# Moving the transfers of the row maxima from SyncE's DMA queue to ScalarE's, in an attention and mixture-of-adapters layer

### Which function is being tuned?

```python
q, k = _apply_rope(q, cos, sin), _apply_rope(k, cos, sin)
scores = jnp.einsum('bhqd,bhkd->bhqk', q, k) * scale
scores = jnp.where(causal, scores, jnp.finfo(scores.dtype).min)
attn = _softmax(scores)                      # subtracts the row maximum
out = jnp.einsum('bhqk,bhkd->bhqd', attn, v)
x = _layernorm(x + out @ w_o.T)
x = _layernorm(x + base(x) + moe(x))
```

### What was edited?

The four transfers per pair of units, one for each part and each block of 128 tokens, become two, one for each part. For this the maxima are stored with the token block as the innermost index, so that a part is one contiguous row of `q_aug`. The two are issued by ScalarE, on its own queue, in the step in which SyncE issued the four, behind the exponentials and the copy of the attention output of that step. The two waits on their arrival count 32 instead of 64 per pair.

```diff
-        neg_max = sb("neg_max", [P, 2, NT, GROUP * R], F32)
+        neg_max = sb("neg_max", [P, 2, GROUP * R, NT], F32)
...
-            def fill_max(b, k):
-                n = GROUPS * b + k
-                sp.wait_ge(turn_free, nth(("max", b, k), TURN) + 1)
-                for c in range(2):
-                    for t in range(NT):
-                        sp.dma_start(q_aug[b % 2][ROWS + c:ROWS + c + 1, GROUP * R * k:GROUP * R * (k + 1), t * P:(t + 1) * P],
-                                     m_part[c][t * GROUP * R:(t + 1) * GROUP * R, :]).then_inc(max_in[n % 2], 16)
...
-                for kind, b, t in tasks(j):
-                    if kind == "max":
-                        fill_max(b, t)
...
-                    pe.wait_ge(max_in[n % 2], 64 * (n // 2 + 1))
+                    pe.wait_ge(max_in[n % 2], 32 * (n // 2 + 1))
...
-                pe.transpose(turn_ps[0:NT * GROUP * R, 0:P], neg_max[:, (GROUPS * b + k) % 2, :, :].rearrange("p t h -> p (t h)"),
+                pe.transpose(turn_ps[0:NT * GROUP * R, 0:P], neg_max[:, (GROUPS * b + k) % 2, :, :].rearrange("p h t -> p (h t)"),
...
+            def fill_max(b, k):
+                n = GROUPS * b + k
+                act.wait_ge(turn_free, nth(("max", b, k), TURN) + 1)
+                for c in range(2):
+                    act.dma_start(q_aug[b % 2][ROWS + c:ROWS + c + 1, GROUP * R * k:GROUP * R * (k + 1), :],
+                                 m_part[c][:, :]).then_inc(max_in[n % 2], 16)
...
                     if 0 <= j - LAG_PV < UNITS and (j - LAG_PV) % 2:
                         attn_high((j - LAG_PV) // 2)
+                for kind, b, t in turns(j, False):
+                    if kind == "max":
+                        fill_max(b, t)
                 for kind, b, t in dense_of(j - 2):
                     if kind == "qkv":
                         split_second(b, t)
...
-                dve.tensor_reduce(neg_max[:, n % 2, t, at:at + heads],
+                dve.tensor_reduce(neg_max[:, n % 2, at:at + heads, t],
...
-                    dve.wait_ge(max_in[(n - 1) % 2], 64 * ((n - 1) // 2 + 1))
+                    dve.wait_ge(max_in[(n - 1) % 2], 32 * ((n - 1) // 2 + 1))
```

### What did one profiled run look like?

How to read it: one execution, slowest core, us unless ns; L and a number is a source line. 1 busy time by engine, 2 the same in 40 slices (tenths; PEclk the granted TensorE clock), 3 DMA queues, 4 the chain that set the end, 5 groups by cost and what they waited for, 6 DMA issues and landing times.

```text
span 317.3 us, 6755 instructions
## 1 busy us (share of the span) xinstructions
PE 262.5 (83%) x2800; PEld 206.2 (65%) x2800; DVE 179.3 (57%) x317; ACT 118.5 (37%) x211; POOL 123.5 (39%) x191
## 2 busy tenths in 40 slices
PE   7872419999959979759998999999899999798590
PEld 7772318878727868536886666778576667577470
DVE  7365005876627675436666686865867762564403
ACT  4344102474244453343443433434234345214202
POOL 4023104555526545274842334453223374235002
PEclk9795756999968999968999999999999999999978
DMA  7303992019961019910000995000201001000001
GB/s 265 134 0 51 118 166 80 1 70 147 127 182 35 2 26 123 118 54 3 2 3 2 128 115 142 3 4 2 67 3 68 3 3 69 2 33 33 2 0 66
DMA packets 13230, 19.46 MB, mean 61 GB/s; under 512 B 2448, under 2 KB 5520, under 8 KB 13200
## 3 DMA queue, kind: packets, MB, share of 16 engines
q1 hardware_dynamic: 13200, 19.03, 33.0%
HBM read 8.93 MB, written 2.10 MB: 35 GB/s over the span
## 4 chain that ended last, share of the span: by engine, by line
PE 54%; DVE 14%; DMA 11%; SPq 10%; ACT 5%; issue 4%; POOL 1%; POOLq 0%; DVEq 0%; ACTq 0%
PE o_ps L427 11%; PE acc L294 7%; PE acc L295 6%; PE acc L296 6%; DMA q_aug<-m_part 6%; PE score L382 5%; SPq L236 4%; DVE o_inv L746 4%; DMA k_aug<-part 4%; SPq L239 3%; PE score L385 3%; PE st_a L404 3%; PE acc L466 3%; DMA x_tok<-in_wqkv 2%; SPq L247 2%
## 5 line engine op out<-in xcount | busy, mean ns | idle before, releaser
L729 DVE TENSOR_REDUCE neg_max<-score 128x2 f32<-128x512 f32 (+1 forms) x96 | 63.6, 681 | 56.8 <-PE score L385 56.8
L382 PE MATMUL score<-k_aug,q_aug 96*128 96x128 bf16 (+1 forms) x256 | 46.3, 258 | 12.7 <-DMA k_aug<-part 11.7
L961 POOL TENSOR_SCALAR_AFFINE_SELECT prob<-prob 128x512 f32<-128x512 f32 x64 | 40.4, 656 | 31.0 <-ACT prob L555 30.9
L385 PE MATMUL score<-mask_b,ident_b 128*128 128x128 bf16 x256 | 44.2, 228 | 0.0
L382 PEld LDWEIGHTS score<-k_aug,q_aug 96*128 96x128 bf16 x256 | 26.2, 103 | 22.1 <-DMA k_aug<-part 12.0
L427 PE MATMUL o_ps<-prob,v_pad 128*32 128x128 f32 (+1 forms) x512 | 35.0, 343 | 6.5 <-DVE attn L749 6.2
L555 ACT ACTIVATE prob<-st_a 128x1024 f32<-128x1024 f32 x32 | 32.6, 1018 | 8.0 <-PE st_a L404 7.4
L427 PE MATMUL o_ps<-prob,one_pad 128*32 128x128 f32 (+1 forms) x512 | 34.5, 338 | 0.0
L294 PE MATMUL acc<-xT_hi,wq_hi 128*128 128x256 f32 x68 | 22.4, 329 | 10.9 <-DVE xT_lo L696 9.3
L967 POOL TENSOR_TENSOR aT_lo<-attn,aT_hi 128x256 fp32r<-128x256 f32 x16 | 11.8, 739 | 49.5 <-ACT aT_hi L565 49.5
L565 ACT ACTIVATE aT_hi<-attn 128x256 fp32r<-128x256 f32 x16 | 6.7, 417 | 63.0 <-DVE attn L749 62.9
(11 more groups left out here) (173 smaller groups left out, 588.0 us busy)
## 6 DMA issues: line engine op xcount, KB each, us to landing
q_aug<-part SPq DMA_DIRECT2D x24, 256.0 KB, 8.4
xT_raw<-in_xT SPq DMA_DIRECT2D x4, 512.0 KB, 6.6
x_tok<-in_x SPq DMA_DIRECT2D x4, 512.0 KB, 7.3
out<-raw SPq DMA_DIRECT2D x8, 256.0 KB, 2.0
k_aug<-part SPq DMA_DIRECT2D x24, 64.0 KB, 7.8
raw<-in_wqkv SPq DMA_DIRECT2D x3, 384.0 KB, 5.8
raw<-in_wo SPq DMA_DIRECT2D x4, 256.0 KB, 11.7
q_aug<-m_part SPq DMA_DIRECT2D x64, 2.0 KB
```

Source lines behind the costliest of these rows:

```text
L382: pe.matmul(score[use % 2][:, i * width:(i + 1) * width], q[0:ROWS, R * g + r, t * P:(t + 1) * P], k[0:ROWS, g, 0:width], start=True, stop ...
L385: last = pe.matmul(score[use % 2][:, (i + 1) * width - P:(i + 1) * width], ident_b[:, :], mask_b[:, :], start=False, stop=True)
L729: dve.tensor_reduce(neg_max[:, n % 2, t, at:at + heads], score[use % 2][:, :].rearrange("p (h k) -> p h k", h=heads), AX.X, ALU.max, negat ...
L961: pool.affine_select(out=v, in_=v, compare_op=ALU.is_ge, fill=0.0, base=0, pattern=[[0, R], [1, P]], channel_multiplier=-1).then_inc(maske ...
```

### What were the times without the change?

| what | value |
|---|---|
| time, median of 3 runs | 317.95 us (317.5 to 319.35) |
| profiled execution, its own time | 319.03 us |
| span of its profile | 317.3 us |
| mean granted TensorE clock | 0.927 |
| TensorE busy | 262.5 us (83%) |
| VectorE busy | 179.3 us (57%) |
| GpSimd busy | 123.5 us (39%) |
| ScalarE busy | 118.5 us (37%) |
| chain that ended last, DMA / SPq share | 11% / 10% |
| q_aug<-m_part transfers | 64 of 2.0 KB |

### What was predicted before the run?

TensorE sets the pace, standing still twice for maxima queued behind the fill. Gains (1.96 - 1.34) + (2.85 - 1.34) = 2.13 us off 317.95 gave 315.8 us, range 312.8 to 319.0.

### What happened to the run time?

Slower: a run takes 1.8% more time than it did.

The changed kernel took 324.59 us (median, 321.24 to 325.43) against 317.73 us for the kernel before on the same chip: 1.0177 times as long, with a 95% interval of 1.0121 to 1.0233. Measured a second time, beside other kernels, it took 325.4 us, 1.0232 times (1.0142 to 1.0323). It is slower by about 2%.

What follows compares the result with a forecast made beforehand.

Steps and rivals of the forecast that it cites:

- The change takes the maxima off that queue, so TensorE can run the transposed scores while the fill is still in flight.: Row maxima leave SyncE's queue, where they follow twelve fill transfers; TensorE runs st_a, 1.03 us, twice, before the fill lands.
- the whole gain: At TensorE's two standstills: 0.93 + 1.03 = 1.96 us and 1.82 + 1.03 = 2.85 us, before subtracting ScalarE's delay.
- The bound of the gain at the second standstill: Before unit 12's transposed scores: unit 16's scores, next on TensorE, need the fill, limiting the gain to 2.85 us.
- In steady state ScalarE has room for it.: ScalarE can take two issues, 1.34 us per pair of units, except before a fill, where copies run back to back.
- 1.34 us of delay: Two issues on ScalarE at 0.67 us each make each fill start 1.34 us later, subtracted at both standstills.
- The strongest way to the other side: Maxima wait in DMA engines behind fill data, landing about 1 us later in each place; about 320 us; slower 0.20.
- the two standstills: TensorE waits 4.14 and 4.35 us for row maxima before the transposed scores of units 4 and 12.

Runs made afterwards that it cites:

- Small fills: Fill transfers for the third and fourth sequence cut to 2 rows of 16: kernel before 311.21 us (0.9747 times), changed kernel 319.93 us (0.9972 times).

### Why was the prediction wrong?

The prediction was 315.8 us (312.8 to 319.0); the changed kernel took 324.59 us, and 325.4 us in a second measurement.

**The main cause** of the loss is the place of the two issues in ScalarE's step: behind the copy of the attention output, which waits for VectorE. With only these two statements exchanged, so that the same two transfers go out on the same queue ahead of that copy, the kernel took 317.27 us, 0.9967 times the kernel before (0.9919 to 1.0014). The place costs in two ways. The maxima are issued some 2.8 us after they are ready (split at 79.73 us, issued from 82.49 us on), and ScalarE's issuing delays the copies behind it. But even ahead of that copy the change gained nothing beyond the noise, because of the next point.

**"The change takes the maxima off that queue, so TensorE can run the transposed scores while the fill is still in flight."** This is the step that failed first; it carried the whole gain, 1.96 us at TensorE's first long wait (before the transposed scores of unit 4) and 2.85 us at the second. A queue of their own did not carry the maxima past the fill's data. In the changed kernel they landed 10 us after the issue and 1.2 us after the fill (93.13 against 91.91 us), and the wait at unit 4 grew from 4.14 to 5.39 us; the median of all their transfers from issue to landing was 1.8 us. At the second place the wait fell from 4.35 to 2.23 us, but not for the reason given: there too the maxima landed behind the fill, by 1.5 us (141.10 against 139.59 us), and TensorE had less to wait because it came to this place 5.2 us later (138.87 instead of 133.70 us), the maxima only 3.05 us later. What did shorten the wait was to issue the maxima ahead of some of the fill, on SyncE's queue: at unit 4 to 1.80 us with two of the twelve transfers held back behind them (313.61 us in all). By the Trainium skill ("DMA: Bandwidth & Descriptors", section "Issuing engines are not separate DMA queues") transfers from ScalarE and SyncE run on the same DMA engines, and issuing from both saves only the time to issue. The trace agrees: the maxima had a queue without other work and still took 10 us.

**The bound of the gain at the second standstill** was put in the wrong step. The prediction named units 12 and 16; the wait at 138.05 us is that of unit 10, in the step that also takes the scores of unit 14. Those belong to a sequence that is long filled, so the fill did not bound the gain there by way of the scores. By the trace ScalarE stood in the way, which blocks in the step before on the same fill (5.32 us) with the copy of the fourth sequence's queries; no run shows that bound by itself.

**"In steady state ScalarE has room for it."** On average it has (37% busy), but not behind the copy of the attention output, where the next copies are the ones others wait for. The prediction counted 1.34 us of delay, and only on the start of the fills. That term was about right: counted from the same unit, the first of these fills started 1.30 us later and the second 0.90 us. What it left out is the copy of the next input, xT_hi, which stands shortly behind the issues and which VectorE and TensorE need. Ahead of the second fill the issues left ScalarE idle 0.79 us; TensorE waited 0.9 us longer (2.56 us) for what VectorE makes from that copy, and then ran at a granted clock of 0.68 instead of 1.00 from 119.40 to 124.20 us. Between units 7 and 8 the step took 10.73 us instead of 8.46.

Of the 4.7 us lost up to unit 8 in the first trace, 2.27 us lie in that step, 0.93 us at the xT_hi of the sequence before (unit 1 to 2, 7.21 against 6.28 us), and 1.46 us in the step of the first long wait (unit 3 to 4, 12.52 against 11.06 us). Most of the 1.46 us is the fill: counted from unit 3, ScalarE's copy that waits for it started after 11.30 us instead of 10.13, while the maxima followed the fill by 1.22 us instead of 0.93. With 0.85 us of idle copies in place of the issues, and the transfers left on SyncE, that step took just as long (12.47 us); but the stretch up to unit 8 lost only 1.8 us, and the kernel took 320.97 us, 1.0107 times. Why the issues cost more there than idle copies of about their length is open.

**The strongest way to the other side** had been named: small transfers behind the fill's data, issued only after the attention copy, landing 1 us later in each of two places, about 320 us with the delayed fills. That the maxima still wait behind the fill's data is what happened, but the prediction gave slower a chance of only 0.20, and the loss was mis-sized: it reached 324.59 us, and the wait grew by 1.25 us at the first place and shrank by 2.12 us at the second. With the issue alone as late, on SyncE's queue and without a delay on ScalarE, the kernel took 325.83 us, 1.0205 times. Late maxima can also meet other transfers: in the slowest execution of the changed kernel those for unit 20, ready at 200.83 us, went out at 204.84 us beside the load of x, and held TensorE for 2.23 us. The costs of ScalarE's time and of the late issue don't add up (1.07% and 2.05% alone, about 2% together), so no exact split between the two is given.

**What was right:** the two standstills wait for the maxima behind the fill's data. Small fills for the later sequences removed the wait at unit 10 in both kernels, and a gain was to be had there. With the maxima ahead of part of the fill, the queries of the second sequence sent earlier and the projections of the fourth spread, the kernel took 308.33 us, 0.9642 times (0.955 to 0.9734).

### What carries over to other kernels?

A second queue can save time to issue; here it was no fast lane past data that were already on their way (10 us from issue to landing). If a small transfer must arrive first, issue it first, or hold back what it must not wait for. Before an engine is given an issue, look at what stands in front of it in that engine's program (here a copy that waits 3.7 us for another engine) and at what stands behind it, not at the engine's mean load: the same two issues, a statement earlier, lay for the most part in idle time, and the kernel took 317.27 us, no longer than before.

### What did the runs show that was not expected?

- Transfers of 4 KB on an otherwise empty queue took 1.6 us from issue to landing at best and 10.0 us at worst in the changed kernel, the worst while the fill was in flight. The Trainium skill ("DMA: Bandwidth & Descriptors", section "Queues, rings and completion order") says that each DMA engine takes turns between the queues it has work for, a packet at a time. If that let a small transfer pass a long backlog, it did not show here: the maxima landed close to the fill's end, 1.2 us behind it when issued after it and 1.35 us ahead of it when issued shortly before its last two transfers.
- A short wait of TensorE can come with a loss greater than itself: 0.9 us more of waiting for xT_lo was followed by a stretch at a granted clock of 0.68 (1.00 in the same work before), and the step grew by 2.27 us.
- The two issues on ScalarE's queue take 1.15 to 1.21 us, but ScalarE is idle for only about 0.8 us behind the copy, since they start together with that copy (115.28 us both).
- A wait that is removed can reappear at the next transfer in the queue: with six of twelve transfers held, TensorE no longer waited for the maxima at unit 10, and VectorE waited for the load of x until 127.68 us instead (118.83 + 8.85), and later for a store of the result until 186.07 us (177.94 + 8.13); the kernel took 310.62 us, not less than with two held (308.33 us, on another chip).
